# Moving the GpSimd work of two early tiles behind the weight loads in a fused scan and feed-forward kernel

### Which function is being tuned?

```python
# per batch element, x is [4096, 1024]
g, v, d = x@Wg + bg, x@Wv + bv, x@Wd + bd
a  = 0.001 + 0.998 * sigmoid(d)
h  = scan over time: h[t] = a[t]*h[t-1] + sigmoid(g[t])*tanh(v[t])
x  = layernorm(x + h)                       # over the 1024 channels
xr = mu_r*x + (1-mu_r)*x_prev ; xk = mu_k*x + (1-mu_k)*x_prev   # x_prev: one step earlier
x  = layernorm(x + sigmoid(xr@W_r.T) * (square(relu(xk@W_k.T)) @ W_v.T))
```

### Which lines change?

From slab 27 on, GpSimd no longer puts `xs_one` of tile 1 and `z0_add` between the slabs: it queues all slabs first. Then it waits for 47 casts, queues the load of tile 2 into `stage` (before: after a wait for all 48 casts), does the eight `z0_add` with their bf16 copies and squares, and then the eight `xs_one` of tile 1. The orders of the other engines are as before.

```diff
                 if s % 3 == 2 and 5 <= s <= 26:
                     xs_one(0, (s - 5) // 3)
-                if s % 2 == 1 and 27 <= s <= 41:
-                    xs_one(1, (s - 27) // 2)
-                if 33 <= s <= 40:
-                    z0_add(s - 33)
+            W(g, "pool", s_wcast, NSLAB - 1)
+            x_dma(g, "pool", stage, 2, 0, 4, s_xst, 16)
+            x_dma(g, "pool", stage, 2, 4, 8, s_xst, 16)
+            for ke in range(NB):
+                z0_add(ke)
+            if NT > 1:
+                for ke in range(NB):
+                    xs_one(1, ke)
...
                 if i == 0:
-                    prefetch(2)
                     prefetch(3)
                 else:
                     prefetch(i + 3)
```

### What did one profiled run look like?

The page is one execution under the profiler, slowest core; times in us unless marked ns, Lnnn a source line. Parts: engine busy times, 40 slices in busy tenths (PEclk is TensorE's granted clock), DMA queues, the critical chain, the costliest instruction groups (busy, mean ns, idle before and its releaser), DMA issues.

```text
span 1207.7 us, 21174 instructions; the slowest of 8 cores (1194.8 to 1207.7 us)
## 1 busy us (share of the span) xinstructions
PE 882.6 (73%) x6528; PEld 671.7 (56%) x6528; DVE 662.5 (55%) x1039; ACT 549.6 (46%) x1182; POOL 524.9 (43%) x776
## 2 busy tenths in 40 slices
PE   2464188796978888787978787887879687865553
PEld 1353067574756566564847575756748474744342
DVE  1333272756556484837465565848374655657354
ACT  2132045455464536454554546364545545442332
POOL 3579444444344453544444444534444343432201
PEclk9688579798988889897989888988989898886777
DMA  6665611121211201121212111011212120100102
GB/s 177 206 207 177 208 36 36 36 71 36 71 35 36 70 11 62 36 71 36 71 36 71 36 42 65 18 54 36 71 36 71 36 71 1 45 27 1 36 1 70
DMA packets 46811, 75.83 MB, mean 63 GB/s; under 512 B 3184, under 2 KB 36976, under 8 KB 46704
## 3 DMA queue, kind: packets, MB, share of 16 engines
q0 software_dynamic: 11712, 39.85, 10.1%
q1 hardware_dynamic: 18096, 17.85, 4.9%
q10 hardware_dynamic: 16896, 16.78, 4.2%
HBM read 57.69 MB, written 16.78 MB: 62 GB/s over the span
## 4 chain that ended last, share of the span: by engine, by line
PE 42%; ACT 16%; DVE 16%; issue 13%; POOL 7%; DMA 4%; DVEq 0%; ACTq 0%; POOLq 0%; SPq 0%
PE po L617 8%; PE psb L564 7%; PE pkr L597 5%; PE pkk L597 5%; PE pg L552 4%; ACT rk L387 4%; PE pv L552 4%; ACT kab L390 4%; PE pd L552 4%; DVE z L503 3%; POOL xs L231 3%; DVE xrk L516 2%; PE psb L571 2%; DVE row_t L485 2%; DVE row_mq L481 2%
## 5 line engine op out<-in xcount | busy, mean ns | idle before, releaser
L552 PE MATMUL pg<-xbf,wbwg 128*128 128x256 bf16 x1024 | 157.6, 305 | 161.7 <-ACT sg L340 88.7
L275 POOL TENSOR_TENSOR z<-z,xnew 128x256 f32<-128x256 f32 x120 | 127.6, 1064 | 242.4 <-DVE carry L448 216.0
L552 PEld LDWEIGHTS pg<-xbf,wbwg 128*128 128x128 bf16 x1024 | 104.6, 107 | 214.0 <-issue 193.7
L231 POOL TENSOR_TENSOR xs<-sg,tv 128x256 f32<-128x256 f32 x128 | 118.8, 928 | 156.0 <-ACT sd L346 152.4
L552 PE MATMUL pv<-xbf,wbwv 128*128 128x256 bf16 x1024 | 156.9, 304 | 0.0
L340 ACT ACTIVATE sg<-pg,bpk_s 128x256 f32<-128x256 f32 x128 | 60.4, 472 | 203.8 <-POOL aa L233 131.6
L532 DVE TENSOR_TENSOR z<-rbuf,po 128x256 f32<-128x256 f32 x128 | 53.9, 421 | 180.4 <-PE po L617 180.4
L552 PE MATMUL pd<-xbf,wbwd 128*128 128x256 bf16 x1024 | 146.2, 290 | 0.0
L617 PE MATMUL po<-kab,wbwvf 128*128 128x256 bf16 x1024 | 114.5, 272 | 21.9 <-ACT kab L390 21.9
L552 PEld LDWEIGHTS pv<-xbf,wbwv 128*128 128x128 bf16 x1024 | 111.9, 109 | 23.9
L443 DVE TENSOR_TENSOR_SCAN z<-aa,carry,xs 128x256 f32<-128x256 f32 x128 | 117.4, 917 | 13.0 <-DVE carry L448 6.6
(11 more groups left out here) (121 smaller groups left out, 1501.6 us busy)
## 6 DMA issues: line engine op xcount, KB each, us to landing
xnew<-xT SPq DMA_DIRECT2D x32, 512.0 KB, 4.7
yT<-y ACTq DMA_DIRECT2D x32, 512.0 KB, 4.1
stage<-xT POOLq DMA_DIRECT2D x28, 512.0 KB, 4.6
stage<-wg POOLq DMA_DIRECT2D x8, 256.0 KB, 4.6
xrk<-wd POOLq DMA_DIRECT2D x8, 256.0 KB, 5.2
stage<-wvf POOLq DMA_DIRECT2D x8, 256.0 KB, 6.8
stage<-wv POOLq DMA_DIRECT2D x6, 256.0 KB, 6.0
xrk<-wg POOLq DMA_DIRECT2D x6, 256.0 KB, 4.3
```

Of the source, the lines that this page charges most:

```text
L231: INC(g.tensor_tensor(out=blk(xs, ke), in0=half(sg, ke % 2), in1=half(tv, ke % 2), op=ALU.mult), "pool", s_attnv, 1)
L275: INC(g.tensor_tensor(out=blk(Z(i + 1), ke), in0=blk(Z(i + 1), ke), in1=blk(xnew, ke), op=ALU.add), "pool", s_z, 1)
L552: ins = t.matmul(out=bank[:, 0:N], lhsT=wtile(w, ke, kd), rhs=xbf_blk(ti, kd), start=(kd == 0), stop=(kd == NB - 1))
```

### How long did it take before?

| | us |
|---|---|
| median of 3 runs | 1203.41 (1201.8 to 1203.51) |
| profiled execution, its own time | 1209.37 |
| span of its slowest core (core 4) | 1207.7 |
| spans of the 8 cores | 1194.8 to 1207.7 |
| PE busy | 882.6 (73%) |
| DVE busy | 662.5 (55%) |
| ACT busy | 549.6 (46%) |
| POOL busy | 524.9 (43%) |

### What was expected?

Up to trio (2, 0), weight loads and GpSimd work between them were taken to bound the start. Weights 10 us earlier but work exposed behind them put that trio 14 us later: 1203.4 + 14 = 1217 us, range 1209 to 1225.

### What happened to the run time?

The kernel now needs 0.72% more time.

The changed kernel takes 1214.84 us against 1205.09 us before (medians of 25 runs each). The ratio is 1.0072, with a 95% interval of 1.0058 to 1.0085: slower by 0.7%, about 8.7 us. The ratio leaves out executions in which one die ran longer at a lower clock, while the medians are of all, and so the two medians differ by a little more, 9.8 us. The profiled execution took 1214.17 us, 4.8 more than the one of before. That one, at 1209.37, stood 4.3 us above its own kernel's median, so differences between these two traces come out smaller than the timed one, and what the traces show as earlier comes out too large.

The account below looks back on a forecast made before the run.

Parts of the forecast that it names:

- The last cast comes 10 us earlier: In the weight loads: 17 slabs without GpSimd's work between them put the last cast at 131 us, 10 us earlier.
- The step that failed: In the weight loads: DMA engines move 260 GB/s near the end, 2.0 us for a slab of 512 KB.
- From the last cast to trio (2, 0) 34 us instead of 10: Behind the loads: GpSimd's adds, five trios, six evacuations and the cast of tile 2 put trio (2, 0) at about 165 us.
- The sum: At trio (2, 0): earlier weights and exposed work together start it at about 165 us instead of 151, 14 us later.
- A shift of that trio reaches the end almost whole: After trio (2, 0): tiles follow in dependent steps, so its 14 us shift reaches the end almost whole.
- The exposed work is overlapped and the gain of the loads kept: Behind the loads: statistics and existing waits largely overlap exposed work, keeping 10 us; about 1197 us, chance of faster 0.05.

### Why was the prediction right, and which term was mis-sized?

The prediction gave 1217 us, 14 above the time before, in a range of 1209 to 1225. The kernel took 1214.84, 8.7 us (0.7%) more than before by the ratio. Direction and mechanism were right; the sum was too high, by one term. That the absolute time came within 2.2 us is in part luck: the prediction started from 1203.4 us, and before took 1205.09 over 25 runs. Three names are used below: `xs_one` is what GpSimd makes of the evacuated products of one block, the adds are GpSimd's eight `z0_add` of tile 0 with their copies and squares, and trio (2, 0) is the first block of products of tile 2.

- **Main cause.** Moving `xs_one` of tile 1 behind the weight loads lays tile 1's trios and evacuations open. ScalarE's evacuation n waits for `xs_one` n-2, so after two blocks it idled 49.98 us, with TensorE behind it. The work then stood between the last cast (122.52) and trio (2, 0) (157.66), in series with the eight adds. With `xs_one` of tile 1 alone put back between the slabs the kernel took 1198.86 us, 0.6% faster than before; with the adds alone put back it took 1215.68 us, 0.8% slower. So the move of `xs_one` turned a gain into the loss.
- **"The last cast comes 10 us earlier": the mis-sized term.** It came 18.9 us earlier on the slowest cores of the two traces (122.52 instead of 141.37). The step that failed took 260 GB/s, the mean of 120 to 140 us, as the pace of an unhindered load, though the DMA engines were busy only 86% of that stretch and GpSimd was still computing in its first 5 us. From 126 to 140 us the same trace has 306 GB/s at 97%. With GpSimd free to queue slabs the changed kernel moved 317 GB/s at 98%, and 524,288 B / 317 GB/s = 1.65 us a slab instead of 2.0. Seventeen slabs took 33.9 us with landing and cast, where the forecast had 34 and 6 more. The stretch also began 2.6 us earlier (1.7 in the mean of eight cores). Part of the 18.9 belongs to the profiled execution of before, which stood 4.3 us above its median; less that, some 15 us is an estimate for an ordinary execution, still more than 10. The Trainium skill, page "DMA: Bandwidth & Descriptors", section Specifications, gives about 358 GB/s as the limit of HBM for one core; the 317 measured here lies below it, which agrees.
- **"From the last cast to trio (2, 0) 34 us instead of 10": right.** It was 35.1 us (157.66 - 122.52) against 9.7 (151.05 - 141.37). The granted clock from 100 to 120 us, in which TensorE did nothing, was 0.50 of full speed, that is 1.2 GHz, and the first eight products behind the loads took 1.86 us, where a group at full clock takes 0.87 behind another and 1.03 behind a pause. The Trainium skill, page "TensorE: Matmul & The Clock Gate", section "What's actually happening", names 1.2 GHz as the clock of an idle array; the trace agrees. Two small sizes were off, one each way: this first trio took 4.87 us instead of 5.6, and trio (2, 0) waited last, on this core, for the 3.3 us of statistics, which the prediction left out, and not for the cast of tile 2 (1.9 us), which ran beside them.
- **The sum.** By the traces, -18.9 + 25.5 = +6.6 us at trio (2, 0), where -10 + 24 = +14 was forecast. The start of the first normalization moved by +5.7 on the slowest cores and by +5.4 in the mean of eight. That this is less than the timed 8.7 fits with a profiled execution of before that was 4.3 us above its median.
- **"A shift of that trio reaches the end almost whole": right.** From the first to the last normalization of a tile the kernel before, the changed one and three variants of it all took 986.4 to 986.7 us, though the first one began anywhere from 145.7 to 162.1.
- **"The exposed work is overlapped and the gain of the loads kept" (1197 us), the strongest way to the other side: did not happen.** The fixed order was as the prediction said. Taking turns between `xs_one` and the adds behind the loads hid the adds in GpSimd's waits and brought 1204.51 us, level with before (ratio 0.9993, 0.9983 to 1.0003). That order got no further; no other order behind the loads was tried.
- **Not seen beforehand: the two halves of the change pull opposite ways.** Moving only the adds is a gain of 0.6%. Put back between the slabs, with `xs_one` left behind the loads, they delayed the last cast by 10.9 us (133.40 instead of 122.52; 8.9 in the mean of eight cores), about what they cost behind the loads, where they run from 123.44 to 133.95. `xs_one` alone between the slabs delayed the last cast by only 4.2 us (126.73 instead of 122.52; 3.6 in the mean) and hid five trios.
- **The delays do not add.** With both halves between the slabs, as in the kernel before, the last cast comes at 141.3 us in the mean of eight cores, 20.2 later than with neither, where 8.9 and 3.6 would make 12.5. Taking the adds out while `xs_one` stays brings it 16.6 us forward, and that is why moving them alone pays. Some 4 us of this may belong to the profiled execution of before.

What share of the adds' delay is GpSimd's time and what share the 1 MB of `xnew`, which comes sooner when the adds do, was not separated by a run.

### What carries over to other kernels?

When the engine that queues the loads also computes, sort what it computes by what waits for it: short work that releases a long chain on other engines (here 1.1 us a block that let a 2.6 us trio run) pays for its delay of the loads; work that nobody needs before the loads end does not pay, above all beside other work that already keeps the engine busy. Behind the loads, put the releasing work first and fill its waits with the rest. And take the pace of an unhindered load from a stretch in which the DMA share is close to one (here 0.97 and 0.98, not 0.86). Whether the slabs are better queued from an engine that computes nothing, such as SyncE, no run here tried.

### What did the runs show of the hardware?

- With all 8 cores loading at once, the slowest core of the changed kernel reached 317 GB/s with 98% DMA share from 100 to 120 us, from transfers of 256 KB queued by GpSimd, five slabs deep. The five cores that loaded through the whole stretch had 288 to 325 GB/s at 0.97 to 0.99.
- With the adds back between the slabs, GpSimd was busy 11.66 of 12 us and the rate was 178 GB/s at 0.62; in the kernel before, with GpSimd busy 18.99 of 20 us, it was 159 at 0.50.
- A pause of 48.55 us cost TensorE little by itself. The chain of the changed kernel, core 6, right behind it:

```profile
135.93 1.86 PE pg L555 x8
137.79 1.71 PE pv L555 x8
139.50 1.30 PE pd L555 x8
140.80 0.87 PE pg L555 x8
```

The three groups of the first trio took 4.87 us. A trio at full clock behind a short pause took 2.78 (in the variant with only the adds late, 101.21 to 103.99 us), so the low clock cost about 2.1 us.
